# ScalarE instead of VectorE makes the high part of the routed tiles' second weights

**Profiler page.** The page is one execution under the profiler, slowest core; times in us unless marked ns, Lnnn a source line. Parts: engine busy times, 40 slices in busy tenths (PEclk is TensorE's granted clock), DMA queues, the critical chain, the costliest instruction groups (busy, mean ns, idle before and its releaser), DMA issues.

```text
span 704.0 us, 15113 instructions
## 1 busy us (share of the span) xinstructions
PE 646.7 (92%) x4349; PEld 570.0 (81%) x4349; DVE 570.8 (81%) x1236; ACT 379.3 (54%) x991; POOL 358.6 (51%) x329
## 2 busy tenths in 40 slices
PE   6899949988898889898899999999999999999995
PEld 4799848877787777777688888888888889888894
DVE  6769649999999999999377777877778777787777
ACT  4423337777777777776444444444444444445442
POOL 4427767776777767776612260722607226072230
PEclk9999979999999999999999999999999999999999
DMA  9989569999999999962300101111011110110001
GB/s 318 413 311 322 217 206 279 308 308 314 311 305 315 304 314 311 305 210 76 98 16 31 38 24 38 37 45 37 22 37 37 45 36 24 37 37 0 20 11 61
DMA packets 63747, 108.82 MB, mean 155 GB/s; under 512 B 6453, under 2 KB 36021, under 8 KB 63709
## 3 DMA queue, kind: packets, MB, share of 16 engines
q1 hardware_dynamic: 37501, 77.68, 34.0%
q10 hardware_dynamic: 23136, 22.29, 10.4%
q0 software_dynamic: 3072, 8.39, 3.7%
HBM read 79.24 MB, written 29.10 MB: 154 GB/s over the span
## 4 chain that ended last, share of the span: by engine, by line
PE 55%; DVE 28%; issue 9%; POOL 3%; ACT 2%; DMA 1%; DVEq 1%; SPq 0%; ACTq 0%
PE bank L433 48%; DVE wdn_r L1050 12%; PE bank L641 5%; DVE xT_r L1043 4%; DVE hT_r L1038 4%; DVE hid L1034 4%; POOL x_slots L369 3%; PE bank L629 1%; DVE wdn_r L1052 1%; DMA acc<-x 1%; PE bank L514 1%; DMA x_t<-x_slots 0%; DVE acc L1122 0%; PE bank L447 0%; DMA x_slots<-xn,slot 0%
## 5 line engine op out<-in xcount | busy, mean ns | idle before, releaser
L382 POOL TENSOR_TENSOR wup_r<-wup,wup_r 128x704 fp32r<-128x704 f32 x91 | 169.4, 1863 | 66.9 <-ACT wup_r L770 66.9
L433 PE MATMUL bank<-wdn_r,hT_r 88*128 88x256 f32 x738 | 118.2, 296 | 0.0
L841 ACT ACTIVATE prob<-bank,nmaxs 128x128 f32<-128x128 f32 (+3 forms) x128 | 65.7, 529 | 72.3 <-DVE nmaxs L1103 72.3
L433 PE MATMUL bank<-wup_r,xT_r 128*128 128x352 f32 x546 | 103.9, 326 | 0.6 <-DVE xT_r L1043 0.6
L433 PE MATMUL bank<-xnT_r,wqk_r 128*128 128x512 f32 x384 | 96.2, 399 | 0.6 <-ACT y_sb L777 0.5
L433 PEld LDWEIGHTS bank<-wdn_r,hT_r 88*128 88x128 f32 x738 | 95.5, 190 | 1.4 <-DVE hT_r L1038 0.7
L1050 DVE CAST wdn_r<-wdn 88x512 fp32r<-88x512 f32 x91 | 92.8, 1020 | 0.0
L433 PEld LDWEIGHTS bank<-wup_r,xT_r 128*128 128x128 f32 x546 | 87.7, 191 | 1.0 <-DVE xT_r L1043 1.0
L433 PEld LDWEIGHTS bank<-xnT_r,wqk_r 128*128 128x128 f32 x384 | 70.8, 190 | 15.8 <-ACT y_sb L777 0.7
L433 PE MATMUL bank<-kT_r,qT_r 128*128 128x256 f32 (+2 forms) x384 | 75.2, 337 | 2.8 <-DVE kT_r L1069 1.7
L390 POOL CAST wo_r<-wo_in 128x256 fp32r<-128x256 f32 x14 | 5.5, 396 | 139.5 <-PE bank L433 139.5
(11 more groups left out here) (149 smaller groups left out, 1270.5 us busy)
## 6 DMA issues: line engine op xcount, KB each, us to landing
wup<-w_up SPq DMA_DIRECT2D x95, 352.0 KB, 6.0
wdn<-w_down SPq DMA_DIRECT2D x95, 176.0 KB
x_slots<-zeros SPq DMA_DIRECT2D x16, 728.0 KB, 18.9
y_slots<-y_sb ACTq DMA_DIRECT2D x45, 256.0 KB, 6.2
x_t<-x_slots ACTq DMA_DIRECT2D x39, 256.0 KB, 6.6
wqk_in<-w_qk SPq DMA_DIRECT2D x16, 257.0 KB, 2.7
wv_in<-w_v SPq DMA_DIRECT2D x8, 256.0 KB, 2.8
wo_in<-w_o SPq DMA_DIRECT2D x16, 128.0 KB, 2.0
```

The costliest lines, as they stand in the source:

```text
L382: pool.tensor_tensor(wup_r[:, LO, w, :], wup[:, (j + 4) % RING, :], value(wup_r[:, HI, w, :]), ALU.subtract).then_inc(e_up, 1)
L433: ins = pe.matmul(out_, stationary(a), moving(b), start=first and m == 0, stop=last and m == 2)
L841: ins = act.activation(prob[:, P_AT[q]:P_AT[q] + keys], banks[bank][:, at:at + keys], ACT.Exp, bias=nmaxs[:, b, q:q + 1], scale=SCALE, acc ...
```

**Old kernel.**

- Time, median of 3: 711.56 us
- Span of the profiled execution: 704.0 us
- Time of the runs, lowest to highest: 710.4 to 711.6 us
- Busy over the span: TensorE, VectorE, ScalarE, GpSimd: 92%, 81%, 54%, 51%
- Busy within 200 to 250 us: TensorE, VectorE, ScalarE, GpSimd: 44.68, 49.31, 37.93, 35.20 us of 50
- DMA within 200 to 250 us: share 1.00, 310 GB/s
- Granted TensorE clock within 200 to 250 us: 1.00
- Weight load `wup`, issue to landing (median, 150 to 300 us): 6.0 us

**Reference program.**

```python
for w13_e, w2_e, cw_e in experts:            # 60 of them
    gu = xn @ w13_e.T                        # (1024, 352)
    h = silu(gu[:, :176]) * gu[:, 176:]
    sparse += cw_e[:, None] * (h @ w2_e.T)   # (1024, 256)
out = x + attention(xn) + shared(xn) + sparse
```

**Change tried.** ScalarE's `e_step` gets a copy of `wdn` into the high part of `wdn_r`, behind its copy of `wup`, with the two waits that VectorE's cast had. VectorE's `e_step` loses the cast and keeps the subtraction that makes the low part.

```diff
--- before.py
+++ after.py
@@ -768,6 +768,12 @@
                     if due(i + 1):
                         act.wait_ge(e_h, i + 1)
                     act.activation(wup_r[:, HI, w, :], wup[:, k, :], ACT.Copy).then_inc(e_uph, 1)
+                if exists(i + 2, TILES):
+                    k, w = (j + 2) % RING, (j + 2) % SHARED
+                    act.wait_ge(ld_dn[k], 16 * (round_of(j, r, 2, RING) + 1))
+                    if due(i - 1):
+                        act.wait_ge(e_y, i - 1)
+                    act.activation(wdn_r[:, HI, w, :], wdn[:, k, :], ACT.Copy).then_inc(e_dnh, 1)
                 if exists(i - 1, TILES):
                     b, k = (j - 1) % 2, (j - 1) % Y_RING
                     act.wait_ge(e_y, i)
@@ -1044,10 +1050,6 @@
                                       ALU.subtract).then_inc(e_xT, 1)
                 if exists(i + 2, TILES):
                     k, w = (j + 2) % RING, (j + 2) % SHARED
-                    dve.wait_ge(ld_dn[k], 16 * (round_of(j, r, 2, RING) + 1))
-                    if due(i - 1):
-                        dve.wait_ge(e_y, i - 1)
-                    dve.tensor_copy(wdn_r[:, HI, w, :], wdn[:, k, :]).then_inc(e_dnh, 1)
                     dve.wait_ge(e_dnh, i + 3)
                     dve.tensor_tensor(wdn_r[:, LO, w, :], wdn[:, (j + 2) % RING, :], value(wdn_r[:, HI, w, :]),
                                       ALU.subtract).then_inc(e_dn, 1)
```

**Forecast.** The prediction took ScalarE to become the bound at 2.49 us a routed tile, where a tile cost 2.60; 0.11 to 0.13 us over some 88 tiles gains 10 to 11 us, giving 701 us, range 694 to 709.

**Outcome.** Faster: a run takes 3.4% less time than it did.

The kernel after takes 686.53 us (median of 4 runs, 682.86 to 689.57) against 710.98 us (705.95 to 711.6): a ratio of 0.9662, with a 95% interval of 0.9613 to 0.9711. The profiled executions have spans of 704.0 and 682.7 us. All of it comes from the routed tiles: from the first y copy to the last it was 230.9 us (104.7 to 335.6) and is 209.7 us (106.0 to 315.7), 0.235 us less a tile, twice what was forecast.

A forecast was written before the change was run, and what follows sets the result against it.

The forecast's parts named there:

- 0.11 to 0.13 us a tile: Routed tiles: the predicted gain per tile, over some 88 tiles, making 10 to 11 us.
- ScalarE becomes the bound at 2.49 us a tile: Routed tiles: ScalarE's four small copies at 0.30, then 0.68, 0.50 and 0.11 us, set the pace after the change.
- the four small ones: ScalarE's four small copies in each routed tile, put at 0.30 us each; two were read at 0.28 and 0.27.
- the 0.11 us for issue: Time per routed tile that ScalarE idles for issue, from 4.3 us over 39 tiles, counted in its tile.
- The floor of 2.33 us: TensorE's own least time per routed tile, from its being busy 44.68 of 50 us.
- VectorE's remaining 1.6 us no longer bind: Routed tiles: without the cast of about 1.0 us, VectorE's remaining 1.6 us a tile stop setting the pace.
- The cast's 1.0 us: VectorE's cast of the second weights in each routed tile, about 1.0 us, which the change takes from VectorE.
- The wait that the prediction did expect: Routed tiles: VectorE's subtraction now waits for ScalarE's copy, and fits beside the y copy and Silu that follow it.
- ScalarE's waits close: Routed tiles: ScalarE's waits for TensorE vanish, as the buffers let TensorE run about a step ahead of ScalarE.
- The strongest way to the other side: Routed tiles: ScalarE's waits for TensorE stay; tile 2.7 us, kernel about 719 us; chance of slower 0.08.
- The transfers' lead absorbs the gain: Weight loads land 6 us after issue, twelve buffers lead by about 30 us; that lead would absorb 10 us.

**Why the prediction was wrong.**

The prediction was 701 us (694 to 709), from 0.11 to 0.13 us a tile; measured are 686.5 us against 711.0, and 0.235 us a tile. The direction held and the size was off by a factor of two. That the tiles waited for VectorE before and that taking work from it helps was right; what VectorE's time consisted of, and what would pace the tiles after, was not.

**Main cause of the outcome.** What paced the tiles before was not VectorE's own work but a loop over two tiles in which GpSimd's subtraction of the first weights held VectorE up. The loop runs from hid, the tile's hidden layer, on VectorE to TensorE's transposes of it, ScalarE's copies up to that of the first weights, GpSimd's subtraction of these, VectorE's next instruction on the second weights, which ended only after GpSimd's had, and the hid two tiles on. When GpSimd's subtraction was cut to 8 columns in the kernel before, the cast fell from 1047 to 413 ns and the kernel from 710.3 to 681.0 us, with the cast still there. The change takes one cast's own time out of that loop: from GpSimd's start to VectorE's next hid went from 2.62 to 2.18 us, and the loop from 5.19 to 4.83 us in the tiles read, 2.60 to 2.38 us a tile on average. Over some 90 tiles that is 20 of the 21 us between the profiled spans.

**The step that failed: ScalarE becomes the bound at 2.49 us a tile.** The prediction added up ScalarE's copies and issue to 2.49 us and let that end the gain. But ScalarE did not set the pace after the change: with its new copy cut to 8 columns the kernel took 685.0 us, the same as with all of it. Its tile was also sized too long: with GpSimd's subtraction cut to 8 columns instead, ScalarE ran without a gap from 110 to 148 us (38.00 of 38 us) and a tile took 2.19 us there. The two copies of weights were about right (the new one holds ScalarE 0.52 us where 0.50 was put, the other 0.68), but the four small ones follow each other in 0.19 to 0.28 us where 0.30 was put, and of the 0.11 us for issue nothing shows in that run. With the 0.28 and 0.27 us that the prediction had read, its sum would have come to about 2.4 us, near the measured 2.38, by luck, as ScalarE was not the bound. The floor of 2.33 us that it gave TensorE was too high as well, as the 2.19 us of the same run shows.

**VectorE's remaining 1.6 us no longer bind.** Its own work is about that, but it stayed busy 50.00 of 50 us. The hold passed from the cast (1047 ns, 413 of its own) to the subtraction, which went from 688 to 1540 ns. With GpSimd's subtraction cut in the kernel after it fell back to 688, VectorE to between 31 and 35 of 50 us, and the kernel to 678.3 us. The cast's 1.0 us was read as the price of the work when 0.63 us of it was waiting; that wait was not removed, it moved. The wait that the prediction did expect, for ScalarE's copy, came to 1.1 us over all tiles.

**ScalarE's waits close.** Right: 14.8 us of waiting ahead of ScalarE's copy of hT, the transposed hidden layer, became 0.0 (150 to 250 us).

**The strongest way to the other side: a longer ScalarE step delays Silu, hid and TensorE in turn.** It did not happen here, but it is real where the work stands ahead of the copy of the first weights: a copy of the same size, into a buffer that nobody reads, cost 0.25 us a tile when added there to the kernel before (726.7 us), and behind it nothing (709.2 us against 710.3). The change put it behind.

**The transfers' lead absorbs the gain.** Right for this change: a load's landing went from 6.0 to 14.7 us (median, the middle of the tiles), and one wait for weights shows, of 0.5 us. But the lead was less than the 30 us of twelve buffers, and it is nearly used up: at the end of the tiles the last load of first weights was issued 22.8 us before its copy began in the kernel before (301.3 and 324.1 us) and 15.1 us in the kernel after (290.3 and 305.4 us). With GpSimd's subtraction cut in the kernel after, waits for weights appear and the tile goes from 2.26 back to 2.56 us.

One other account of the kernel after was at hand: the plain sum of GpSimd's 1.70 us and the subtraction's own 0.69 us is 2.39 us a tile, about the measured 2.38. Two runs speak against it. With ScalarE's new copy put ahead of its copy of the first weights, GpSimd's subtraction still took 1.70 us and VectorE's 745 ns, yet GpSimd began one every 2.22 us from 110 to 148 us. And with ScalarE's new copy cut, the loop read there takes the same 4.83 us (hid at 204.46 and 209.29 us), and from 206.64 to 207.11 us in it neither GpSimd's subtraction nor VectorE's runs.

What stays open is the loop through the tiles in between. There, in the kernel after, hT waits not for TensorE, whose transposes are done at 207.69 us, but until 208.15 us for ScalarE's earlier copies. Two tiles take 4.83 us on that way as well (hid at 206.90 and 211.73 us), and which of the two loops holds the other to its pace was not taken apart.

**What to carry to other kernels.**

An engine at 99% busy may be waiting inside its records: compare an instruction's mean with its shortest record, and with the same instruction where its neighbour is idle (here 413 against 1047 ns), before its time is put in a sum. Moving work off such an engine gave back the work's own time here, and the wait passed to the next instruction that meets the same neighbour. Where an added copy stands in an in-order engine can count for more than its length: in the kernel before, it cost 16 us ahead of the line that starts the neighbour and nothing behind it. That holds while the loop through that line sets the pace: in the kernel after, the copy put ahead cost nothing (680.0 us), as it let VectorE's subtraction finish before GpSimd began.

**What the runs showed of the hardware.**

VectorE's instructions that read and write only SBUF (the cast, and the subtraction with two SBUF inputs), when begun while GpSimd's subtraction runs, end only after it has ended, by 0.28 and 0.54 us in the tiles read, while its subtractions that read PSUM run beside GpSimd at 0.41 us unchanged. The Trainium skill, in "SBUF — State Buffer", section "Who interferes with whom", says that a VectorE instruction with two SBUF inputs contends with a GpSimd instruction that reads SBUF, that whichever comes first keeps the other out, and that one with at most one SBUF input, outside the two-port modes, does not contend. The trace agrees: 688 against 1540 ns for the first kind, 414 and 409 ns before and after the change for the subtraction into hT, which has one SBUF input. The cast has one SBUF input as well and was held (1047 against 413 ns); whether it ran in a two-port mode no run here shows.

It goes both ways: GpSimd's subtraction took 1.70 us when VectorE's subtraction was done or within 0.1 us of its end, and 2.01 us in the tiles of the kernel before in which VectorE's had begun just ahead of it.

The DMA engines read as fully busy at 310 GB/s before and at 325 GB/s after, so a share of 1.00 was not yet the limit; with GpSimd's subtraction cut the tiles went faster still at first (2.19 us in the kernel after) and fell back to the pace of the weights, 2.56 us a tile at 317 GB/s from 250 to 300 us.
